# Spare fp16 products on TensorE in the head of a conditioned transformer block

## The chip, the cores and the metric

The kernel runs on one core of one Trainium2 chip. The metric is device time in microseconds (us) of one launch, of which the median over several runs is compared. Lower is better.

## What is computed

The reference is one transformer block behind a rotation that depends on a condition. `x` is 2 x 1024 x 288, `cond` 2 x 288, `P` 288 x 64. Cut to what matters here:

```python
U, _ = jnp.linalg.qr(P)                    # 288 x 64
v = silu(cond) @ W.T + b                   # 2016 angles for each of the two samples
R = expm(skew(v))                          # two 64 x 64 rotations
z = x @ U
x = x + (z @ R - z) @ U.T
sh1, sc1, g1, sh2, sc2, g2 = split(silu(cond) @ w_mod + b_mod, 6)
qkv = (ln(x) * (1 + sc1) + sh1) @ w_qkv + b_qkv
q, k = ln(q, g_q), ln(k, g_k)              # 16 heads of 18
x = x + g1 * (softmax(q k' / sqrt(18)) v @ w_proj + b_proj)
x = x + g2 * (gelu((ln(x) * (1 + sc2) + sh2) @ w1 + b1) @ w2 + b2)
```

Everything up to the rotation of `x` is called the head below. It is a QR factorisation of one tall matrix and two matrix exponentials, so it is a long chain of small steps, and no tile of tokens can start before it is done.

## The kernel before

Each engine has its own program, written out by hand in order, and waits on semaphores for the others. An engine runs its instructions strictly in the order written.

**The head.** The QR of `P` is done by elimination on 64 x 64 matrices that stay in `ps`, the tensor that TensorE writes and the other engines read. There are 64 columns, and `for it in range(D + LAG)` runs 73 steps, numbered 0 to 72. Three things can happen in a step, in this order on TensorE:

- `update_mn(it - LAG)` in steps 9 to 71: two 64-wide products, into M (L987) and into N (L989). They wait for two operands that VectorE builds (`m_step`), and VectorE's next `m_step` reads M.
- `update_z(it)` in steps 0 to 62: one product of 64 x 64 by 64 x 64 into Z (L973), which waits for two operands from VectorE (`z_step`, the last of them written at L1464). VectorE's next `z_step` reads Z.
- one *extra*, by the table `EXTRAS`: a piece of other work of the head. Steps 5, 6 and 8 to 12 hold pieces of `x @ P` for the first sample (L1015), steps 13 to 24 the angles (L1000), 25 to 29 more of `x @ P`, 30, 32 and 34 pieces of the modulation `silu(cond) @ w_mod` (L1094), 31 and 33 the skew matrix, 35 to 62 the terms and products of the exponential (L1054, L1057, L1081 and others) except step 45, and 64 to 72 modulation again. Steps 0 to 4, 7, 45, 61 and 63 hold none.

VectorE runs, in step `it`, first `m_step(it - 9)` (it begins with a reduction at L1476) and then `z_step(it)`. After step 24, 26 and 28 it also adds up columns of the weights `w_qkv` (L1495), for which it waits until those are loaded. In every eighth step it copies the diagonal of Z out for GpSimd.

All operands of these products are fp32. The trace counts each fp32 product as two instructions: the 63 products of L973 stand as x126.

**Loads.** SyncE issues the loads one after another: `P` (needed at once, semaphore `p_loaded`), the condition, `x` transposed for the first sample, the 2.3 MB `W_fold` of the angles with the small `b_fold` behind it (the angles of step 13 wait for both), then `w_mod`, `w_qkv` and the rest.

**From the last step to the first tiles.** E times Winv (L1131), transposes of the modulation rows (L1109, L1112), Winv times FW (L1135), Y (L1141), `x @ P` for the second sample (L1015), and in between the first token tiles: each of the 16 tiles of 128 tokens is rotated (L1147), normalised on VectorE and GpSimd, turned (L1155, L1157), modulated on ScalarE, split into two fp16 parts on ScalarE and GpSimd, and multiplied by the fp16 weights (L1165, L1166: 21 products of 128 x 128 by 128 x 288 for a tile). Attention over 8 groups of heads and the MLP follow; the change doesn't touch them.

`eye2`, 128 x 64 in fp32, holds two unit matrices below each other. GpSimd sets it first of all (L531 to L533) and then raises `eye_ready`. Banks 6 and 7 of `ps` are used by the head in columns 0 to 287 only.

Of the kernel before, what the change touches and what calls it, by code (L numbers as in the profile page):

```python
# [20 lines left out]
F16 = mybir.dt.float16  # L21
# [10 lines left out]
NT = B * TILES  # L32
# [12 lines left out]
LAG = 9  # L45
# [61 lines left out]
def head_extras():  # L107

    at = [[] for _ in range(D + LAG)]

    def place(kind, first, steps):
        for n, it in enumerate(steps):
            at[it].append((kind, first + n))

    place("z0", 0, (5, 6, 8, 9, 10, 11, 12))
    place("angles", 0, range(13, 13 + 4 * NC))
    place("z0", 7, range(25, 30))
    place("lower", 0, (31,))
    place("skew", 0, (33,))
    place("term", 0, range(35, 35 + 2 * (TAYLOR - 1), 2))  # L120
    place("term", TAYLOR, range(35 + 2 * TAYLOR, 35 + 2 * (ROUNDS - 1), 2))
    place("product", 0, range(36, 36 + 2 * ROUNDS, 2))
    place("mod", 0, (30, 32, 34, 64, 65, 66))
    place("mod", 2 * NC, (67, 68, 69, 70, 71, 72))
    return at


EXTRAS = head_extras()


def build(nc, x, x_t, cond_t, P, P_t, W_fold, b_fold, w_mod, b_mod_cols, b_mod, w_qkv, b_qkv, g_q, g_k,
          w_proj, b_proj, w1, b1_cols, w2, b2, out):
    with ExitStack() as ctx:
        def sb(name, shape, dt=F32):
            return ctx.enter_context(nc.sbuf_tensor(name, shape, dt))

        def sem(name):
            return ctx.enter_context(nc.semaphore(name))

        ps = ctx.enter_context(nc.psum_tensor("ps", [P128, 8, 512], F32))  # L140
# [130 lines left out]
        eye2 = sb("eye2", [P128, D])  # L271
# [57 lines left out]
        eye_ready = sem("eye_ready")  # L329
# [10 lines left out]
        z0_psum, z0_ready = sem("z0_psum"), sem("z0_ready")  # L340
# [616 lines left out]
        @block.tensor  # L957
        def _(pe):
            Z, M, N = ps[:, 0, :], ps[:, 1, :], ps[:, 2, :]
            pe.wait_ge(p_loaded, 32)  # L960
            for c in range(NC):
                pe.matmul(Z[0:D, 0:D], P_sb[:, c, :], P_sb[:, c, :], start=(c == 0), stop=(c == NC - 1))
            pe.wait_ge(eye_ready, 1)
            eye = eye2[0:D, :]
            pe.matmul(Z[0:D, D:2 * D], eye, eye, start=False, stop=False,
                      skip_group_check=True).then_inc(z_ready, 1)
# [3 lines left out]
            def update_z(k):  # L970
                pe.wait_ge(zrow_ready, k + 1)
                pe.wait_ge(zcol_ready, k + 1)
                pe.matmul(Z[0:D, k + 1:k + 1 + D], z_col, z_row[:, k + 1:k + 1 + D], start=False, stop=False,  # L973
                          skip_group_check=True).then_inc(z_ready, 1)

            def pivot_column(j):

                pe.wait_ge(r_ready, 2 * j + 1)
                return pe.matmul(M[0:D, D + j:D + j + 1], eye, diag_r[:, j % 2:j % 2 + 1], start=False, stop=False, skip_group_check=True)

            def update_mn(k):
                pe.wait_ge(w_ready, k + 1)
                pe.wait_ge(c_ready, k + 1)
                rows, cols = w_row[:, k % 2, :], m_col[:, k % 2, :]
                if k % BLK == BLK - 1:
                    pivot_column(k // BLK + 1)
                pe.matmul(M[0:D, k + 1:D], cols, rows[:, k + 1:D], start=False, stop=False,  # L987
                          skip_group_check=True).then_inc(m_ready, 1)
                pe.matmul(N[0:D, k + 1:D], rows, cols[:, k + 1:D], start=False, stop=False,  # L989
                          skip_group_check=True).then_inc(n_ready, 1)  # L990
# [50 lines left out]
            def expm_term(n, squaring):  # L1041


                to, j = 3 + (n + 1) % 2, TAYLOR - n
                if n == 0:
                    pe.wait_ge(skew_ready, 2)
                    pe.wait_ge(const_ready, 1)
                if squaring:
                    pe.wait_ge(x_ready, n)
                for b in range(B):  # L1050
                    rows = halves(b)
                    both = ps[rows, to, 0:2 * D].rearrange("p (m j) -> p m j", m=2)
                    if squaring:
                        pe.matmul(both, scaled_i[rows, 0, :], X[rows, (n - 1) % 2, :, :], start=True, stop=False,  # L1054
                                  tile_position=(D * b, D * b), skip_group_check=True)
                    else:
                        pe.matmul(both, scaled_i[rows, j - 2, :], twice(eye2[rows, :]), start=True, stop=False,  # L1057
                                  tile_position=(D * b, D * b), skip_group_check=True)
# [40 lines left out]
            def modulation_columns(n):  # L1099

                r, part = n // 2, n % 2
                rows = 128 if r == 0 else 64
                if n == 0:
                    pe.wait_ge(ident_ready, 1)
                    pe.wait_ge(z0_ready, NT // 4)
                if part == 0:
                    pe.wait_ge(modrow_ready, r + 1)
                    for c in range(2):
                        pe.transpose(ps[:, (5, 3)[r], P128 * c:P128 * c + rows], mod_row[0:rows, r, P128 * c:P128 * c + P128], ident[0:rows, 0:rows])  # L1109
                else:  # L1110
                    for g in range(PARTS):
                        mm = pe.matmul(ps[REM * g:REM * g + REM, (5, 3)[r], 2 * P128:2 * P128 + rows], mod_row[0:rows, r, 2 * P128:H],  # L1112
                                       ident[0:rows, 0:rows], start=True, stop=True, tile_position=(0, REM * g))
                    mm.then_inc(modT_psum, 1)

            extra = {"angles": angles, "z0": head_z0, "lower": lower_half, "skew": skew_matrix,
                     "term": lambda n: expm_term(n, n >= TAYLOR), "product": expm_product, "mod": modulation}

            for it in range(D + LAG):
                if it == LAG - 1:  # L1120
                    pivot_column(0).then_inc(rcol_ready, 1)
                if LAG <= it < D - 1 + LAG:
                    update_mn(it - LAG)
                if it < D - 1:
                    update_z(it)
                for kind, n in EXTRAS[it]:
                    extra[kind](n)
            pe.wait_ge(x_ready, ROUNDS)
            pe.wait_ge(winv_ready, 1)
            for b in range(B):  # L1130
                mm = pe.matmul(ps[0:D, 3, D * b:D * b + D], E[:, b, :], Winv[:, :], start=True, stop=True)  # L1131
            mm.then_inc(k_psum, 1)
            modulation_columns(0)
            pe.wait_ge(k_ready, 1)
            pe.matmul(ps[0:D, 4, 0:B * D], Winv[:, :], FW, start=True, stop=True).then_inc(k_psum, 1)  # L1135
            modulation_columns(1)
# [158 lines left out]
            for g in range(GROUPS):  # L1295
                for v in range(16):
# [6 lines left out]
                    if g > 0 and v in O_PIECES:  # L1303
                        i = O_PIECES[v]
# [661 lines left out]
```

## Time and profile before

| | us |
|---|---|
| median of 3 runs | 549.49 (548.66 to 549.99) |
| time of the profiled execution | 549.21 |
| its span, first to last instruction | 547.5 |
| head, to the first product of the first token tile (L1165) | 117.3 |
| TensorE busy over the span | 526.2 (96%) |
| ScalarE busy | 379.7 (69%) |
| VectorE busy | 316.4 (58%) |

The span is 1.7 us shorter than the time of the same execution. A busy share says only that an instruction was under way: a product that takes twice as long counts twice. So the shares are read by stage, and the durations of single instructions beside them.

### The profile page before, as it was taken

What the parts mean: (1) busy time and instruction counts of PE and PEld (TensorE: products, weight loads), DVE (VectorE), ACT (ScalarE), POOL (GpSimd) and SP (SyncE); (2) the same over time, 40 slices, a digit from 0 to 9 for tenths busy, and PEclk for the clock granted to TensorE, in tenths of its full rate; (3) what the DMA queues carried; (4) which work ended last, traced back from release to release, by engine and by line L of the source; (5) the groups of instructions that cost most, each with busy time, mean ns of one, the idle gap of its engine ahead of it and who ended that gap; (6) DMA issues with size and microseconds to landing.
All of it is one profiled execution on the core that took longest, in us unless ns stands there. A gap on an engine that the chain in (4) does not pass through costs nothing.

```text
span 547.5 us, 11764 instructions
## 1 busy us (share of the span) xinstructions
PE 526.2 (96%) x4330; PEld 285.1 (52%) x4330; DVE 316.4 (58%) x1101; ACT 379.7 (69%) x633; POOL 159.1 (29%) x317
## 2 busy tenths in 40 slices
PE   4999999999998899999999999999999999999997
PEld 3667787566665222323222222222226888888886
DVE  3788887448888823232221317235257888787773
ACT  1002211268876999999999999999998556656553
POOL 5625441147786500000000000002024434444220
PEclk9999999999999999999999999999999999999999
DMA  7949100740000000003000000030001111211100
GB/s 173 221 111 260 40 6 2 31 48 2 1 1 1 2 1 2 1 5 114 2 1 1 1 1 2 1 98 1 2 1 27 46 40 44 36 47 35 35 23 23
DMA packets 20071, 20.39 MB, mean 37 GB/s; under 512 B 11562, under 2 KB 18155, under 8 KB 19724
## 3 DMA queue, kind: packets, MB, share of 16 engines
q1 hardware_dynamic: 20012, 19.61, 16.6%
q8 instruction: 36, 0.59, 0.5%
q14 instruction: 23, 0.19, 0.1%
HBM read 14.29 MB, written 2.36 MB: 30 GB/s over the span
## 4 chain that ended last, share of the span: by engine, by line
PE 48%; ACT 25%; issue 15%; DVE 8%; POOL 2%; DMA 0%; ACTq 0%; SPq 0%; POOLq 0%; DVEq 0%
ACT arena L915 24%; PE ps L1396 9%; PE ps L1407 5%; PE ps L987 4%; PE ps L973 3%; PE ps L1252 3%; PE ps L1165 3%; PE ps L1238 2%; PE ps L1015 2%; PE ps L989 2%; PE ps L1273 2%; PE ps L1397 1%; PE ps L1094 1%; DVE arena L1869 1%; PE ps L1000 1%
## 5 line engine op out<-in xcount | busy, mean ns | idle before, releaser
L915 ACT ACTIVATE arena<-ps 128x1024 f32<-128x1024 f32 x256 | 235.0, 1288 | 0.8 <-PE ps L1238 0.7
L1252 PE MATMUL ps<-arena,v_op 128*32 128x512 f32 x1024 | 136.2, 604 | 0.4 <-ACT arena L915 0.4
L1238 PE MATMUL ps<-arena 64*128 64x512 f16 x512 | 84.7, 384 | 6.0 <-DVE qkn L1585 0.7
L1238 PEld LDWEIGHTS ps<-arena 64*128 64x128 f16 x512 | 20.5, 93 | 94.0 <-ACT arena L915 86.6
L1396 PE MATMUL ps<-arena 128*128 128x256 f16 x432 | 56.6, 272 | 0.5
L1652 DVE COPY o_acc<-ps 128x512 f32<-128x512 f32 x16 | 11.1, 691 | 79.4 <-PE ps L1252 79.4
L1407 PE MATMUL ps<-arena 128*128 128x288 f16 x288 | 56.5, 286 | 0.0
L946 ACT ACTIVATE arena<-ps,b_sb 128x256 f32<-128x256 f32 x72 | 33.3, 463 | 31.4 <-PE ps L1397 31.4
L674 POOL COPY v_op<-v_all 128x576 f32 (+1 forms) x8 | 5.4, 672 | 166.4 <-PE ps L1252 166.4
L1396 PEld LDWEIGHTS ps<-arena 128*128 128x128 f16 x432 | 41.4, 97 | 9.1 <-DVE arena L1870 2.7
L1874 DVE TENSOR_TENSOR arena<-arena 128x256 f16<-128x256 f32 x72 | 35.6, 509 | 17.2 <-ACT arena L949 15.8
L1165 PE MATMUL ps<-arena 128*128 128x288 f16 x192 | 43.3, 292 | 0.7 <-POOL arena L652 0.7
L1407 PE MATMUL ps<-v_all,arena 128*128 128x288 f16 x144 | 41.2, 286 | 0.0
L1252 PEld LDWEIGHTS ps<-arena,v_op 128*32 128x32 f32 x1024 | 20.3, 108 | 39.9 <-issue 38.3
L1609 DVE COPY arena<-ps 128x1024 f16<-128x1024 f16 x16 | 11.0, 690 | 38.0 <-PE ps L1172 38.0
L973 PE MATMUL ps<-z_row,arena 64*64 64x64 f32 x126 | 28.0, 324 | 4.4 <-DVE arena L1464 4.1
L1407 PEld LDWEIGHTS ps<-arena 128*128 128x128 f16 x288 | 28.2, 98 | 6.7
L949 ACT ACTIVATE arena<-arena 128x256 f16<-128x256 f32 x72 | 30.0, 417 | 2.3
L1165 PE MATMUL ps<-wqkv_low,arena 128*128 128x288 f16 x96 | 27.9, 290 | 0.0
L987 PEld LDWEIGHTS ps<-arena 64*64 64x64 f32 x126 | 18.3, 205 | 17.1 <-DVE arena L1484 13.1
L1172 PEld LDWEIGHTS ps<-ident,arena 128*128 128x128 f16 x256 | 14.5, 97 | 24.2 <-issue 23.3
L987 PE MATMUL ps<-arena 64*64 64x63 f32 (+62 forms) x126 | 25.3, 290 | 0.8 <-DVE arena L1488 0.7
(244 smaller groups left out, 928.7 us busy)
## 6 DMA issues: line engine op xcount, KB each, us to landing
arena<-in_W_fold SPq DMA_DIRECT2D x1, 2304.0 KB, 17.8
x_sb<-in_x SPq DMA_DIRECT2D x2, 1152.0 KB, 10.9
out<-arena SPq DMA_DIRECT2D x16, 144.0 KB, 1.8
arena<-in_w_mod SPq DMA_DIRECT2D x1, 1944.0 KB, 27.0
qkn<-in_w SPq DMA_DIRECT2D x1, 1296.0 KB, 6.7
qkn<-in_x_t SPq DMA_DIRECT2D x1, 1152.0 KB, 7.7
v_all<-in_x_t SPq DMA_DIRECT2D x1, 1152.0 KB, 7.8
qkn<-in_w SPq DMA_DIRECT2D x1, 1152.0 KB, 5.7
```

What stands on the lines that cost most here:

```text
L915: act.activation(prob[:, u % 8, :], ps[:, slot:slot + 2, :].rearrange("p a q -> p (a q)"), ACT.Exp, scale=HD ** -0.5).then_inc(exp_done, 1)
L946: act.activation(hid[:, m, :], ps[:, 3 + m % 3, 0:CH], ACT.Gelu_apprx_tanh, scale=1.0 / W_SCALE, bias=b1_sb[:, m:m + 1]).then_inc(h_ready, 1)
L949: act.activation(hid_h[:, m, :], hid[:, m, :], ACT.Copy).then_inc(hh_ready, 1)
L973: pe.matmul(Z[0:D, k + 1:k + 1 + D], z_col, z_row[:, k + 1:k + 1 + D], start=False, stop=False, skip_group_check=True).then_inc(z_ready, 1)
L987: pe.matmul(M[0:D, k + 1:D], cols, rows[:, k + 1:D], start=False, stop=False, skip_group_check=True).then_inc(m_ready, 1)
L1165: pe.matmul(to, xs[:, j, c, :], w[:, c, cols], start=(c == i == 0), stop=False)
L1172: mm = pe.transpose(to[:, P128 * t:P128 * t + P128], qk_split[:, t, a, 2 * h:2 * h + 2, :].rearrange("p e r -> p (e r)"), ident16[:, :])
L1238: mm = pe.matmul(ps[:, 2 * (n % SLOTS) + e, :], qk_op[rows, 1 - g % 2, 1, h, P128 * kt:P128 * kt + P128], qk_op[rows, 1 - g % 2, 0, h, 512 ...
L1252: mm = pe.matmul(ps[32 * h:32 * h + 32, PV, :], v_op[:, g % 2, kt, h, :], prob[:, (2 * w + h // 2) % 8, 512 * (h % 2):512 * (h % 2) + 512] ...
L1396: pe.matmul(to, w[:, c, cols], xs[:, c, :], start=(c == i == 0), stop=False)
L1407: mm = pe.matmul(ps[:, 6 + j, 0:H], h[:, m, tokens], w[:, m, :], start=(m == i == 0), stop=(m == FF - 1 and i == 2))
L1874: dve.tensor_tensor(hid_l[:, m, :], hid[:, m, :], hid_h[:, m, :], ALU.subtract).then_inc(hl_ready, 1)
```

## The change

TensorE gets 72 more products. Each multiplies the 128 x 64 fp32 tensor `eye2`, read as 128 x 128 in fp16, by itself, and adds into columns 384 to 511 of bank 6 or 7 of `ps`, which nobody reads. No other engine gets an instruction or a wait. Their places:

- 14 at the very start, before the wait for `P`. The wait for `eye_ready` moves up in front of them.
- 7 in each of the steps 0 to 4 and 7, which hold no extra.
- 3 in each of the steps 45, 61 and 63, which hold none either. Ahead of the first of them stands a wait for `z0_ready`, which was raised by step 30.
- 5 after the products with Winv (L1131) and 2 after the first transposes of the modulation rows.

```diff
             Z, M, N = ps[:, 0, :], ps[:, 1, :], ps[:, 2, :]
+            eye16 = eye2[:, :].bitcast(F16)
+
+            def spare(bank, times, start=False):
+
+                for i in range(times):
+                    pe.matmul(ps[:, bank, 384:512], eye16, eye16, start=(start and i == 0), stop=False, skip_group_check=True)
+
+            pe.wait_ge(eye_ready, 1)
+            spare(7, 14, True)
             pe.wait_ge(p_loaded, 32)
             for c in range(NC):
                 pe.matmul(Z[0:D, 0:D], P_sb[:, c, :], P_sb[:, c, :], start=(c == 0), stop=(c == NC - 1))
-            pe.wait_ge(eye_ready, 1)
             eye = eye2[0:D, :]
...
+            late = set()
+
+            def late_spare():
+                if not late:
+                    pe.wait_ge(z0_ready, NT // 4)
+                spare(6, 3, not late)
+                late.add(6)
+
             for it in range(D + LAG):
...
                 for kind, n in EXTRAS[it]:
                     extra[kind](n)
+                if not EXTRAS[it]:
+                    spare(7, 7) if it < LAG else late_spare()
...
             mm.then_inc(k_psum, 1)
+            spare(6, 5)
             modulation_columns(0)
+            spare(6, 2)
             pe.wait_ge(k_ready, 1)
```

TensorE's order at the start of the program, before (L962 is P'P, L965 to L968 set up Z, M and N):

```order
L962 MATMUL ps<-arena 64x64 x3
L965 MATMUL ps<-eye 64x64
L967 MATMUL ps<-P_top,eye 64x64
L968 MATMUL ps<-eye,P_top 64x64
L973 MATMUL ps<-z_row,arena 64x64 x6
L1015 MATMUL ps<-qkn,arena 64x128 x2
```

and now. The lines below the new code have moved down by 8 (P'P is L971, `update_z` L981), and L965 is now the line of the spare products:

```order
L965 MATMUL ps<-eye 128x128 x14
L971 MATMUL ps<-arena 64x64 x3
L973 MATMUL ps<-eye 64x64
L975 MATMUL ps<-P_top,eye 64x64
L976 MATMUL ps<-eye,P_top 64x64
L981 MATMUL ps<-z_row,arena 64x64
L965 MATMUL ps<-eye 128x128 x7
L981 MATMUL ps<-z_row,arena 64x64
```

Fourteen spare products now stand in front of P'P, and seven between one update of Z and the next.

TensorE's order behind the last step of the loop, before (L1131 is E times Winv, L1109 a transpose, L1135 Winv times FW):

```order
L1094 MATMUL ps<-arena,silu 32x144 x4
L1131 MATMUL ps<-Winv,qkn 64x64 x2
L1109 MATMUL ps<-ident,o_acc 128x128 x2
L1135 MATMUL ps<-qkn,Winv 64x128
L1112 MATMUL ps<-ident,o_acc 32x128 x3
```

and now (here the lines have moved by 8 to 20: L1102, L1149, L1117, L1155 and L1120 are the same five):

```order
L1102 MATMUL ps<-arena,silu 32x144 x4
L1149 MATMUL ps<-Winv,qkn 64x64 x2
L965 MATMUL ps<-eye 128x128 x5
L1117 MATMUL ps<-ident,o_acc 128x128 x2
L965 MATMUL ps<-eye 128x128 x2
L1155 MATMUL ps<-qkn,Winv 64x128
L1120 MATMUL ps<-ident,o_acc 32x128 x3
```

Seven spare products stand between the products with Winv and the one with FW.

## Rows read from the trace of the kernel before

**Rows 1.** The page, part 2: granted clock in 40 equal slices of the span.

```profile
PEclk9999999999999999999999999999999999999999
```

**Rows 2.** Busy time by stretch: each engine's busy us and instructions, granted clock, DMA share, GB/s.

```profile
60.00:93.00 33.00, 31.43 (x308) 26.94 (x312) 27.46 (x209) 4.58 (x14) 12.89 (x27) 1.00 0.02 4
...
34.00:35.00 1.00, 1.00 (x13) 0.62 (x14) 0.68 (x6) 0.00 (x0) 0.00 (x0) 1.00 0.05 21
...
544.00:545.00 1.00, 0.23 (x2) 0.00 (x0) 0.70 (x2) 0.00 (x0) 0.00 (x0) 1.00 0.00 0
...
546.00:547.00 1.00, 0.00 (x0) 0.00 (x0) 0.00 (x0) 0.00 (x0) 0.00 (x0) 0.72 0.41 148
```

**Rows 3.** Timeline of TensorE around 119 us: start us, duration us, what.

```profile
118.98 0.45 PE L1165 MATMUL ps<-arena 128*128 128x288 f16 x1
119.22 0.45 PE L1165 MATMUL ps<-wqkv_low,arena 128*128 128x288 f16 x1
...
119.87 0.29 PE L1165 MATMUL ps<-wqkv_low,arena 128*128 128x288 f16 x1
119.99 0.29 PE L1165 MATMUL ps<-arena 128*128 128x288 f16 x1
```

**Rows 4.** Groups by line and form, L1147, 60 to 119 us: busy us, mean ns.

```profile
L1147 PE MATMUL ps<-arena 64*128 64x288 f32 x8 | 2.7, 765 | 0.0
```

**Rows 5.** The same group, 121 to 166 us.

```profile
L1147 PE MATMUL ps<-arena 64*128 64x288 f32 x24 | 4.5, 455 | 0.0
```

**Rows 6.** Timeline of all engines, 0 to 9 us.

```profile
1.88 0.10 POOL L533 MEMSET neg_half<- 128x1 f32 x1
...
3.54 0.46 SPq L437 DMA_DIRECT2D bf<-in_b_fold  x1
...
3.56 0.90 PE L962 MATMUL ps<-arena 96*64 96x64 f32 x6 [3.56 <-DMA P_top<-in_P]
...
5.53 0.44 PE L973 MATMUL ps<-z_row,arena 64*64 64x64 f32 x2 [0.23 <-DVE arena L1464]
...
6.62 0.44 PE L973 MATMUL ps<-z_row,arena 64*64 64x64 f32 x2 [0.66 <-DVE arena L1464]
```

**Rows 7.** DMA issues, 0 to 60 us: KB, us from issue to landing.

```profile
bf<-in_b_fold SPq DMA_DIRECT2D x1, 8.0 KB, 17.8
```

**Rows 8.** Timeline: TensorE in steps 13, 29, 40, 64, 71.

```profile
22.25 0.65 PE L1000 MATMUL ps<-arena,silu 96*32 96x128 f32 x8
...
45.06 0.41 PE L987 MATMUL ps<-arena 64*64 64x43 f32 x2
...
60.78 0.40 PE L987 MATMUL ps<-arena 64*64 64x32 f32 x2
...
91.17 0.36 PE L987 MATMUL ps<-arena 64*64 64x8 f32 x2
...
99.52 0.34 PE L987 MATMUL ps<-arena 64*64 64x1 f32 x2
```

**Rows 9.** Timeline: VectorE in steps 24 and 25, 41 and 42.

```profile
37.57 0.73 DVE L1495 TENSOR_REDUCE qkn<-arena 128x32 f32<-128x576 f32 x1
38.23 0.14 DVE L1476 TENSOR_REDUCE pivot<-ps 64x1 f32<-64x2 f32 x1
...
61.22 0.15 DVE L1476 TENSOR_REDUCE pivot<-ps 64x1 f32<-64x2 f32 x1 [0.33 <-PE ps L987]
...
62.48 0.15 DVE L1476 TENSOR_REDUCE pivot<-ps 64x1 f32<-64x2 f32 x1 [0.18 <-PE ps L987]
```

**Rows 10.** Timeline behind the loop: first read of a rotated tile, first turn, first fp16 product.

```profile
107.48 0.46 DVE L1561 TENSOR_TENSOR x_cur<-ps,x_sb 128x288 f32<-128x288 f32 x1 [1.81 <-PE ps L1147]
...
110.71 0.69 PE L1155 MATMUL ps<-ident,xn_c 128*128 128x128 f32 x2
...
117.33 0.42 PE L1165 MATMUL ps<-arena 128*128 128x288 f16 x1
```

**Rows 11.** Timeline of TensorE: fp16 products of 128 x 128 by 128 x 128.

```profile
176.20 1.05 PE L1172 MATMUL ps<-ident,arena 128*128 128x128 f16 x16 [0.39 <-DVE arena L1550]
```

## Prediction

> **What bounds the kernel now.** I read the clock first. The page's row says that TensorE was granted its full clock in every slice [rows 1], and the table by stretch gives 1.00 for the head as well; only behind the last product, which ends in the slice from 544 us, does it fall, to 0.72 for 546 to 547 us [rows 2]. The timeline contradicts that row for the head. The same fp16 product of 288 columns starts every 0.24 us at 119.0 us and every 0.12 us from 119.87 us on [rows 3]. 288 columns in 0.24 us are 1.2 GHz, in 0.12 us 2.4 GHz. The rotation of a tile, the same form on both sides, takes 765 ns before and 455 ns after [rows 4, 5], 0.595 of it. So the head runs at the lower of the two levels up to 119.8 us, and the row shows 1.00 there because no change was recorded.
>
> What the engine did before the clock rose: for 100 us fp32 products, nearly without a pause (31.43 of 33 us busy from 60 to 93 us [rows 2]), and no rise; then 2.4 us of fp16 products of 128 x 128 from 117.33 us on [rows 10], and it rose. Busy time alone doesn't raise it here; these fp16 products did.
>
> The Trainium skill ("TensorE: Matmul & The Clock Gate", section "Seeing it yourself") warns that the recorded clock events can be unreliable and asks to cross-check them. By the clock row alone the head would be at 2.4 GHz already, the change would have nothing to win, and the sum would be that of the fourth rival. Rows 3 to 5 decide against the row.
>
> Then I read what the head waits for, by steps. From step 13 (its extra starts at 22.25 us) to step 71 (99.52 us) the spacings of the M product give: step 29 to 40, 15.72 us for 11 steps, 1.43 each; 40 to 64, 30.39 us for 24, 1.27 each; 64 to 71, 8.35 us for 7, 1.19 each [rows 8]. VectorE is the next limit: 27.46 us busy in 33 us [rows 2], which at 1.27 a step is 1.05 us a step, and it idles 0.18 to 0.33 us for TensorE's product into M [rows 9].
>
> **The change part by part.** Nothing is removed; TensorE alone gets 72 products.
>
> *Their own price.* The nearest row is 16 fp16 products of 128 x 128 by 128 x 128 in 1.05 us at the full clock, 66 ns each [rows 11]; at the low clock twice that, 0.13 us, at least 0.107 (128/288 of 0.24 us). The first 14 can start when the unit matrices are set, at 1.98 us; `P` is there at 3.56 us [rows 6]. At 0.107 they end at 3.48 us and cost nothing, at 0.13 us at 3.8 us and cost 0.3. In the steps 0 to 4 and 7 TensorE sits idle 0.66 us between two updates of Z [rows 6]; 7 products take 0.46 us at the full clock (hidden), 0.75 to 0.92 at the low one (0.1 to 0.26 us late, each time). The groups of 3 take 0.2 us at the full clock, in steps without an extra: nothing. The 7 behind the loop take 0.46 us, partly while ScalarE copies: I charge 0.3 us.
>
> *What the full clock gives*, if it comes and stays. The early steps give little: the angles in step 13 wait for `b_fold`, issued at 3.54 us and landed 17.8 us later, at 21.3 us [rows 6, 7], against 22.25 us now. If TensorE is early, it waits there. From then on VectorE sets the pace: at least 1.05 us a step, by the gaps it now has 1.08 (62.48 - 61.22 - 0.18 us [rows 9]) and the copy of the diagonal in every eighth step. I take 1.12, the value nearest to that step, and keep 1.05 and 1.20 as bounds.
>
> - Step 24: 11 steps of 1.12 from 21.4 us end at 33.7 us, but VectorE's column sum waits for `w_qkv`. The DMA share is down to 0.05 in 34 to 35 us [rows 2], so it lands at about 35.0. The sum now starts at 37.57 and step 25 at 38.23 us; then at 35.0 and 35.7. **2.5 us**.
> - Steps 25 to 41: 38.23 to 61.22 us now [rows 9]; 16 x 1.12 plus two more sums of 0.66 are 19.2 us. **3.8 us**.
> - 24 steps of 1.27 at 1.12: **3.5 us**.
> - The last 7 steps, 1.19, are led by TensorE in turn with VectorE; I take 1.05. **1.0 us**.
> - From 99.52 us to the first read of a rotated tile, 107.48 us [rows 10], TensorE is the pace; 8.0 us times 0.595 [rows 4, 5] save **3.2 us**. The 3.2 us from there to the first turn (VectorE and GpSimd) stay. The 6.6 us from the turn to the first fp16 product save **2.7 us** by the same ratio. The products up to 119.8 us take half of 2.4 us: **1.2 us**.
>
> Sum: 2.5 + 3.8 + 3.5 + 1.0 + 3.2 + 2.7 + 1.2 = 17.9 us, less 0.3: 17.6. What follows moves up as a whole, since no load of the later stages is late. Against the profiled execution's 549.2 us that is 531.6; the median lies 0.3 above that execution: **532 us**. Bounds: with 1.05 a step (47 steps, 3.3 us) and the whole stretch behind the loop halved (3 us more) 525.5; with 1.20 a step and 3 us behind the loop 538.5.
>
> Whether the clock *stays* is not in the trace: it shows no stretch of 64 x 64 fp32 products at 2.4 GHz. So each microsecond of the 17.6 has a lower bound of nothing. For staying speaks that the attention, where fp32 products stand beside fp16 ones, kept it [rows 1], and that the only fall came behind the last product of the program [rows 2]. The groups of 3 stand in the steps with the fewest products. I take it as staying.
>
> **The rivals.**
>
> 1. *It rises and falls back part of the way.* The waits for `b_fold` (1 to 2 us, nothing on TensorE) and `w_qkv` (1.3 us) come only because the steps got faster, and by the rows a clock once lost isn't raised again by these fp32 products. Lost behind step 41 or in the last steps, 6 to 11 us of the sum remain: 538 to 543 us. The Trainium skill (same page, section "HAM oscillation — how this bites in real kernels") describes waits for DMA that put the engine back to the low clock each time. No run here shows it inside a kernel.
> 2. *It falls in the wait of step 13 already.* Then the 0.9 us that the load leaves is all there is, and the late spare products are paid at the low clock (0.3 us, and 0.5 to 0.9 behind the loop): 549 to 550 us, no change.
> 3. *It never rises; slower.* Place: the 0.66 us gap of the steps 0 to 4 and 7. TensorE is in order, so the next update of Z stands behind seven products of 0.107 to 0.13 us: 0.1 to 0.26 us late, six times, which is 0.5 to 1.6 us; with 0 to 0.3 at the start and 0.5 to 1.2 later, 1.0 to 3.1 us: 550.5 to 552.6 us, about 551.3. It decides if these short bursts, with fp32 updates between them, don't raise the clock as the unbroken run of fp16 products from 117.33 us on did [rows 3, 10].
> 4. *The clock row is right*, the head is at 2.4 GHz already and the products are of no use: the 0.3 us that they cost at that clock are added, 549.8 us, no change. Rows 3 to 5 all but exclude it.
>
> **How the numbers follow.** My forecast 0.58, with its own range of 525.5 to 538.5 us. Rival 1: 0.13. Rival 2: 0.10. Rival 3: 0.18. Rival 4: 0.01. A measurement here can tell about 0.2% (1.1 us) from no change. Faster: forecast and rival 1, 0.71. Same: most of rivals 2 and 4 and the cheapest end of rival 3, 0.11. Slower: 0.18. To leave out no more than 2 in 10 the range reaches over rivals 1 and 2 to the low edge of rival 3: 525.5 to 550.5 us.
>
> **What would show it.** The granted clock recorded as risen before 15 us and no fall until the end; the first fp16 product of the tiles at about 101 us instead of 117.3; steps 41 to 64 at 1.1 us with VectorE without idle time; rotations at 455 ns in all the head; TensorE idle before the first angle product at 21.3 us. Wrong it is if the rotations still take 765 ns at 106 us, or if the steps keep 1.27 us at the full clock, which would mean that the round trip and not TensorE's rate sets them.

## The result: 0.4% slower, and the clock never rose in the head

| | before | after |
|---|---|---|
| median of 20 runs | 549.2 us | 551.04 us |
| lowest, highest | 547.69, 551.66 us | 548.13, 553.69 us |
| profiled execution | 549.21 us, span 547.5 us | 550.71 us, span 549.0 us |
| ratio after to before | | 1.0041, 95% interval 1.0028 to 1.0054 |

The forecast of 532 us was wrong, and the time lies just outside its range. What happened is the third rival. The page of the profile of the changed kernel shows full clock in every slice, as [rows 1] did:

```profile
PEclk9999999999999999999999999999999999999999
```

The first change of the clock that this trace records is at 120.89 us, and the rotations of the tiles say what it was ahead of that. By line and form from 60 to 121 us, L1167 (L1147 before) still takes the 765 ns of [rows 4]:

```profile
L1167 PE MATMUL ps<-arena 64*128 64x288 f32 x8 | 2.7, 765 | 0.0
```

The timeline of TensorE at the start (start us, us, what, idle before and its releaser) shows what the spare products (L965) do there:

```profile
2.03 1.68 PE L965 MATMUL ps<-eye 128*128 128x128 f16 x14 [2.03 <-POOL neg_half L533]
3.63 0.90 PE L971 MATMUL ps<-arena 96*64 96x64 f32 x6
...
5.60 0.44 PE L981 MATMUL ps<-z_row,arena 64*64 64x64 f32 x2 [0.23 <-DVE arena L1484]
5.97 0.93 PE L965 MATMUL ps<-eye 128*128 128x128 f16 x7
6.83 0.47 PE L981 MATMUL ps<-z_row,arena 64*64 64x64 f32 x2
```

P'P starts at 3.63 us instead of 3.56. Seven spares, from 5.97 to the next update of Z at 6.83 us, take 0.12 us each, the rate of the lower level. The idle time ahead of the update is gone, and two updates stand 1.23 us apart (5.60 to 6.83) instead of the 1.1 of [rows 6]. By step 9 the delay is 1.41 us:

```profile
17.01 0.44 PE L995 MATMUL ps<-arena 64*64 64x63 f32 x2
...
62.18 0.40 PE L995 MATMUL ps<-arena 64*64 64x32 f32 x2
...
91.21 0.35 PE L995 MATMUL ps<-arena 64*64 64x9 f32 x2
```

(This is the product into M in the steps 9, 40 and 63; step 9 stood at 15.60 us before, as a row under "Undo the early groups" shows, and step 40 at 60.78 [rows 8].) Behind the loop:

```profile
101.03 0.34 PE L995 MATMUL ps<-arena 64*64 64x1 f32 x2
...
103.24 0.72 PE L965 MATMUL ps<-eye 128*128 128x128 f16 x5
```

Step 71 is 1.51 us late (99.52 in [rows 8]). And at the first products of the tiles:

```profile
119.35 0.42 PE L1185 MATMUL ps<-arena 128*128 128x288 f16 x1
...
120.95 0.29 PE L1185 MATMUL ps<-arena 128*128 128x288 f16 x1
```

The first tile product is 2.02 us late (117.33 in [rows 10]): 0.07 at the start, 1.34 in the early steps, 0.10 through the three late groups, 0.51 behind the loop. The full rate begins 1.6 us after that product here, 2.5 us after it in [rows 3]; the products in those 0.9 us take half the time, which gives back 0.45 us. That leaves the 1.5 us by which the spans differ.

### The profile page after: what moved, and what is told of

It reads as the page before. It is cut to its first block, busy times and chain, and to the rows that moved or that the text cites. A ratio compares the mean times of both kernels' runs of the same rounds, so it can differ in the third digit from the quotient of the medians.

```text
span 549.0 us, 11908 instructions
## 1 busy us (share of the span) xinstructions
PE 534.0 (97%) x4402; PEld 291.7 (53%) x4402; DVE 316.7 (58%) x1101; ACT 379.6 (69%) x633; POOL 158.8 (29%) x317
## 4 chain that ended last, share of the span: by engine, by line
PE 51%; ACT 25%; issue 14%; DVE 7%; POOL 2%; ACTq 0%; POOLq 0%; DVEq 0%
ACT arena L915 24%; PE ps L1416 9%; PE ps L1427 5%; PE ps L995 4%; PE ps L1185 3%; PE ps L981 3%; PE ps L1272 3%; PE ps L997 2%; PE ps L1258 2%; PE ps L1023 2%; PE ps L1293 2%; PE ps L965 2%; PE ps L1417 1%; PE ps L1102 1%; DVE arena L1889 1%
## 5 line engine op out<-in xcount | busy, mean ns | idle before, releaser
L981 PE MATMUL ps<-z_row,arena 64*64 64x64 f32 x126 | 28.2, 325 | 0.8 <-DVE arena L1484 0.5
```

## The experiments

Two things had to be told apart: what raises the clock, and what keeps it. The first two kernels put a series of products ahead of P'P and take the spares of the change out of the steps and of the gaps behind the loop. Where only one execution was taken of a kernel, its clock is read from the trace, and its time is no more than a hint.

### What raises it: a ladder of shapes

```diff
-            spare(7, 14, True)
+            spare(7, 1, True)
...
+            fp32_half(64)        # 128 rows, 64 columns
+            fp16_quarter(128)    # 64 rows, 64 columns
+            fp16_half(128)
+            spare(7, 128)
+            fp16_half(200)
+            fp16_quarter(200)
+            fp32_half(100)
+            fp32_quarter(64)
```

> The spare products of the steps and gaps are out; in their place TensorE runs a ladder ahead of P'P: 64 fp32 products of 128x64 by 128x64, 128 fp16 products of 64x64 by 64x128, 128 of 128x64 by 128x128, 128 of 128x128 by 128x128, and then down again: 200 of 128x64, 200 of 64x64, 100 fp32 of 128x64, 64 fp32 of 64x64 by 64x64. Theory A (kind of work: only fp16 products on the whole array raise the clock, and fp32 products on a quarter of it neither raise nor hold it): the first product at the full rate lies in the fourth stage, the clock falls again by the last stage at the latest, and the head behind the ladder runs at the low clock; about 549 + 97 = 646 us. Theory B (the products of the change were of the right kind but too few at a stretch; once risen, the clock is held by fp32 products): it rises in the third or fourth stage and stays until the end, with the head at the full clock: about 549 + 92 - 17 = 624 us. Theory C (any dense work raises it, the head is only too full of waits): it rises in the first stage, at about 8 us.

Measured: 622.68 us (one execution). TensorE's timeline, and the stretches (stretch, its length, busy us and instructions of TensorE, its weight loads, VectorE, ScalarE and GpSimd, granted clock, DMA share, GB/s):

```profile
2.25 9.19 PE L973 MATMUL ps<-eye 128*64 128x64 f32 x128
11.37 7.63 PE L981 MATMUL ps<-eye 64*64 64x128 f16 x128
...
26.17 2.06 PE L985 MATMUL ps<-eye 128*64 128x128 f16 x34 [1.80 <-issue]
```

```profile
2.30:5.60 3.30, 3.30 (x32) 3.30 (x32) 0.00 (x0) 0.21 (x1) 2.79 (x7) 1.00 0.66 148
5.70:11.30 5.60, 5.60 (x99) 5.60 (x97) 0.00 (x0) 0.00 (x0) 2.49 (x5) 1.00 1.06 241
...
47.10:58.30 11.20, 11.20 (x201) 11.11 (x201) 0.00 (x0) 0.00 (x0) 0.00 (x0) 1.00 0.01 3
70.20:77.70 7.50, 7.50 (x128) 7.44 (x128) 0.00 (x0) 0.00 (x0) 0.00 (x0) 1.00 0.01 2
77.80:80.70 2.90, 1.55 (x16) 1.13 (x16) 1.18 (x9) 0.00 (x0) 0.00 (x0) 1.00 0.00 0
80.80:93.00 12.20, 9.30 (x58) 6.17 (x58) 7.56 (x53) 0.28 (x1) 5.16 (x19) 0.50 0.00 1
```

The recorded rise is at 5.62 us, inside the fp32 products: 32 in the 3.30 us ahead of it, 99 in the 5.60 us behind it, 0.10 and 0.057 us each. The 200 fp16 products of 64 rows from 47.10 us on take 11.2 us, 57 ns each, the rate of 2.4 GHz; in the 7.63 us of the first 128 they are 60. So the fp32 products of 128 rows raised it, and every unbroken run of products behind them kept it, 64 rows of fp32 included. Whether fp16 products of 64 rows would have raised it, the ladder doesn't show, since the clock was up when they came. The loop lost it in its second step (recorded fall at 80.71 us), behind 2.90 us of which TensorE is busy 1.55. The reading of [rows 2] in the prediction, that busy fp32 work doesn't raise the clock and fp16 work does, falls: what separates the head from the tiles is not the number format. The time is near the 624 us of theory B by luck: the ladder took less time than priced, because the clock rose in its first part, and the head ran at the low level.

### What raises it: groups of spares among 64-row products

```diff
...
+            mixed(12, 3)     # 12 times: three fp32 products of 64 rows, then 3 spares
+            mixed(10, 7)
+            mixed(8, 12)
+            mixed(6, 20)
+            spare(7, 128)
+            mixed(12, 12)
+            mixed(14, 7)
+            mixed(16, 3)
+            mixed(16, 1)
+            fp32_quarter(64)
```

> The spare products of the steps and gaps are out; ahead of P'P TensorE runs steps of three fp32 products of 64x64 by 64x64 (as a step of the loop has) and k spare fp16 products, without any wait: 12 steps with k=3, 10 with 7, 8 with 12, 6 with 20, then 128 spare products alone, then down: 12 steps with k=12, 14 with 7, 16 with 3, 16 with 1, and 64 fp32 products alone. At the low clock a step takes 0.64 us and 0.12 us for each spare product. Theory A: with k=3 no rise, with k=20 or the 128 alone a rise; on the way down a fall between k=7 and k=0, and a head at the low clock. Theory B: a rise at k=12 to 20 and no fall down to k=0, the head at the full clock (rotations at 455 ns). If even k=3 raises the clock, the share is not what the change lacked, but the waits between its bursts.

Measured: 681.19 us (one execution). From the timeline of TensorE, in which six L977 are the two passes of three fp32 products:

```profile
36.60 0.90 PE L977 MATMUL ps<-eye 64*64 64x64 f32 x6
...
38.73 0.56 PE L977 MATMUL ps<-eye 64*64 64x64 f32 x6
...
109.44 0.56 PE L977 MATMUL ps<-eye 64*64 64x64 f32 x6
...
112.10 0.90 PE L977 MATMUL ps<-eye 64*64 64x64 f32 x6
...
118.42 13.92 PE L977 MATMUL ps<-eye 64*64 64x64 f32 x128
```

TensorE was busy without a pause from 2.2 us on, and the groups of 3 and of 7 ran 33 us at the low level without a rise; it came in the groups of 12 (0.90 us before, 0.56 after 38.7 us). On the way down it lasted through 12, 7 and 3 and was lost among the single ones (recorded fall at 110.23 us). The 64 products of 64 rows at the end, dense for 13.9 us, did not raise it, where those of 128 rows in the ladder did. So an unbroken stream with groups of 3 or of 7 did not raise the clock here, and groups of 3 kept it that had not raised it.

### Undo the early groups

```diff
-                    spare(7, 7) if it < LAG else late_spare()
+                    late_spare() if it >= LAG else None
```

> The change without the 7 products in the steps 0 to 4 and 7; the 14 at the start, the 3 in three late steps and the 7 behind the loop stay. All theories: no rise in the head. If the price of the change lies where its trace shows it, in six steps that wait 0.17 us each behind the seven products, 1.0 to 1.4 us come back: ratio to the kernel before 1.001 to 1.002 against 1.004 of the change. If the price lies elsewhere (behind the loop, or in the later stages), the ratio stays at 1.003 to 1.005.

Measured: 549.56 us (548.35 to 550.93, 12 runs) beside 549.18 for the kernel before (17 runs), ratio 1.0009, interval 0.9995 to 1.0024. Step 9, in the timelines of before and of this kernel:

```profile
15.60 0.47 PE L987 MATMUL ps<-arena 64*64 64x63 f32 x2
```

```profile
15.66 0.47 PE L995 MATMUL ps<-arena 64*64 64x63 f32 x2
```

The step is at 15.66 us instead of 17.01. The early groups cost 1.35 us there and 1.5 us in the medians (551.04 and 549.56, with 549.20 and 549.18 for the kernel before); they are most of the loss, and what is left can't be told from no change.

This kernel's profiled execution shows something else. The order behind the loop is that of the changed kernel, but the recorded rise is at 116.26 us, ahead of the first fp16 product of the tiles; the next two start 0.14 and 0.12 us behind it, at the full rate:

```profile
117.23 0.30 PE L1185 MATMUL ps<-arena 128*128 128x288 f16 x1
```

So the rise at the end of the head, too, needs no fp16 product of a tile: here it came among fp32 transposes of 128 rows and fp32 pieces of `x @ P`.

### A longer start

```diff
-            spare(7, 14, True)
+            spare(7, 64, True)
```

> The change with 64 instead of 14 spare products ahead of P'P, 50 x 0.12 = 6.0 us more at the low clock. Theory A: the clock rises within or just behind them (5 to 10 us), falls back before step 13, and the rest of the head is at the low clock: P'P starts 3 to 6 us late, about 553 to 557 us. Theory B: it rises there and stays; step 13 waits for b_fold at 21.3 us, so that the late start costs little: 531 to 535 us. Theory D (length of the burst does not matter at all): no rise, 551 + 6.0 = 557 us.

Measured: 551.64 us (one execution). TensorE's start, and the stretches:

```profile
2.03 5.32 PE L965 MATMUL ps<-eye 128*128 128x128 f16 x64 [2.03 <-POOL neg_half L533]
```

```profile
5.40:15.50 10.10, 8.22 (x104) 6.29 (x101) 4.27 (x29) 0.00 (x0) 3.04 (x6) 1.00 1.04 228
15.70:24.00 8.30, 8.23 (x57) 5.75 (x57) 5.83 (x42) 0.55 (x2) 5.99 (x21) 0.50 1.01 239
```

Unbroken, the same spares raise the clock (recorded at 5.35 us). It lasts through the steps 0 to 4 with 7 spares each and is lost at 15.6 us, behind the steps 5 and 6, which hold pieces of `x @ P` and no spare. That is theory A, whose 553 to 557 us were too high: P'P starts 3.7 us late (7.28 us), but the steps at the full clock win back some of it. So more is missing from the change than a longer start: the loop doesn't keep what the start gives.

### What keeps it: 3, 5 or 8 spares in every step

These kernels have the long start, at least 3, 5 or 8 spares in every step but step 30 (the other numbers stand in the expectations), and groups in the gaps behind the loop. The loop of the first of the three:

```diff
-                if not EXTRAS[it]:
-                    spare(7, 7) if it < LAG else late_spare()
+                if it < LAG:
+                    spare(7, 7 if not EXTRAS[it] else 3)
+                elif it < 30:
+                    spare(7, 3)
+                elif it > 30:
+                    late_spare(5 if it >= D else 3 if EXTRAS[it] else 5)
...
```

> 64 spare products at the start and 3 in every step but step 30 (7 in the empty ones of the first nine, 5 in empty late ones and behind step 63), 6, 4, 5, 6, 10, 5 and 10 in the gaps behind the loop. Theory: the clock that the long start raised is kept only where every step holds a share of work over all 128 rows. If 3 a step are too few, it falls between step 6 and step 13 as with the long start alone, each further spare is then paid at the low clock (about 0.12 us each where TensorE is the pace): 3 x 50 steps x 0.12 us at the most, 18 us, less what the steps' idle time takes: 552 to 570 us. If 3 are enough, the steps go at 1.05 to 1.15 us and the rotations at 455 ns: 530 to 540 us. Rival (the waits for the loads in steps 13 and 24 decide, not the work in the steps): falls at one of the two waits, 545 to 560 us, with all of these numbers.

> As the kernel with 3 a step, with 5 (8 in empty late ones, 7 behind step 63, 4 more in steps 23 to 25). Theory: 5 spares at the full clock are 0.3 us, which fits the idle time of TensorE in a step paced by VectorE, so steps stay at 1.05 to 1.15 us; if that is enough to keep the clock, 530 to 540 us; if not, 5 x 50 x 0.12 us at the most are paid at the low clock: 555 to 580 us. Rival (the waits decide): falls at the wait of step 13 (21 us) or 24 (35 us), later than in the kernel with the long start alone, and 555 to 580 us.

> As the kernel with 3 a step, with 8 (11 in empty late ones, 10 behind step 63, 4 more in steps 23 to 25). Theory: 8 spares are 0.5 us at the full clock; TensorE has then about 1.1 to 1.2 us of work a step and is the pace beside VectorE; the clock is kept through the loop: 532 to 542 us. If it falls all the same, 8 x 50 x 0.12 us at the most: 570 to 600 us. Rival (the waits decide): the clock record shows the fall at 21 or 35 us, whatever the number.

Measured: 577.58, 584.85 and 604.82 us (one execution each; before 551.75). All three lie above the ranges expected, whose sums price the spares of 50 steps and not those behind the loop. With 3 the clock fell at 15.6 us, as with none:

```profile
5.50:15.60 10.10, 8.68 (x109) 6.55 (x106) 4.33 (x29) 0.00 (x0) 3.04 (x6) 1.00 1.03 225
15.70:34.00 18.30, 18.29 (x144) 11.97 (x145) 10.80 (x78) 0.55 (x2) 9.26 (x29) 0.50 0.97 224
```

Groups of 3 had kept it in the mix, where TensorE never paused; here it is busy 8.68 of 10.10 us. With 5 and with 8 it fell at the same 35.3 us, a time that the rival had named: step 24, the wait for `w_qkv`. But TensorE's timeline shows another stop, first with 5, then with 8:

```profile
31.76 0.43 PE L1008 MATMUL ps<-arena,silu 96*32 96x128 f32 x8
33.40 0.44 PE L965 MATMUL ps<-eye 128*128 128x128 f16 x5 [1.21 <-issue]
...
35.37 0.45 PE L981 MATMUL ps<-z_row,arena 64*64 64x64 f32 x2
```

```profile
31.06 0.32 PE L995 MATMUL ps<-arena 64*64 64x55 f32 x2
33.18 0.32 PE L997 MATMUL ps<-arena 64*64 64x55 f32 x2 [1.81 <-issue]
```

TensorE stood for 1.21 and 1.81 us in different steps and on different lines, and the profile knows no semaphore that it waited for. In both traces 705 records of TensorE (weight loads, products and waits) precede the stop. The ladder has a stop of 1.80 us too, in the middle of dense products that wait for nothing (its row at 26.17 us), and there too 705 precede it. The same count in three kernels points to a place in the instruction stream. The Trainium skill ("Runtime: NRT & Kernel Launch", section "Instruction fetch mechanics") says that each engine's instructions are refilled in blocks over a DMA queue of its own, mostly hidden. The first part fits: the DMA packets of these traces have instruction packets of 16 KB on a queue (8) that is not the one of the loads (1), one of them between 20 and 34 us in either kernel. That the refill was not hidden, 1.2 to 1.8 us, is what these rows add, if that is the stop's cause; no record names it. The kernel before has started 433 by 33 us, its 705th at 48.3 us, and shows no stop of that kind from 25 to 50 us.

### Wider spares: the same work in fewer instructions

One spare instruction now takes up to four units, a unit being the 128 columns of one spare so far.

```diff
-                for i in range(times):
-                    pe.matmul(ps[:, bank, 384:512], eye16, eye16, start=(start and i == 0), ...)
+                for i in range(0, times, 4):
+                    k = min(4, times - i)
+                    pe.matmul(ps[:, bank, 0:P128 * k]..., eye16, repeated(eye16, k), ...)
...
+                    spare(7, 7 if not EXTRAS[it] else 4)      # second kernel: 6
...
+                    late_spare(5 if it >= D else 6 if EXTRAS[it] else 8)   # 7, 8, 10
```

> A spare instruction now takes the unit matrix four times (up to 512 columns), so that the same work needs a quarter of the instructions. 64 units of 128 columns at the start, 7 in each empty step up to 7, then 4 in every step to 29, 6 from 31 on (8 in empty ones, 5 behind step 63), 8, 5, 4, 4, 8, 12, 4 and 12 in the gaps behind the loop. Theory (spares of over 128 rows in every step keep the clock; with 5 and 8 single ones it was lost at 35.3 us because TensorE stood for 1.2 and 1.8 us behind its 704th instruction, waiting for no semaphore): with a quarter of the instructions that stop is gone or later, the clock stays up through the loop, steps take 1.10 to 1.20 us (VectorE), rotations 455 ns; 532 to 541 us. Rival (4 units a step are too few, by what the kernel with 3 showed): falls before step 13, or among the angle steps, with 560 to 575 us. Rival (the stop is a wait for a load, not for instructions): it comes at 31 to 33 us again, and the clock falls at about 35 us; 560 to 575 us.

> As the kernel with wide spares, with 6 units up to step 29, 8 from 31 on (10 in empty ones, 7 behind step 63). Theory: more margin for the clock, but TensorE (0.8 us of its own work beside the angles, and 0.38 of spares) becomes the pace at 1.2 to 1.3 us a step; the clock stays up; 536 to 546 us. Rival (too few units) would still hold here: a fall in the kernel with 4 and none here. Rival (the stop is a wait for a load): falls at about 35 us in both.

Measured: 592.55 and 591.8 us (one execution each; before 549.11), both far above what was expected. Neither kernel shows a stop of over 1 us in the first 60 us, which bears out the instructions as its cause. With 4 units the clock fell at 24.64 us:

```profile
14.00:24.60 10.60, 9.99 (x79) 5.45 (x77) 7.98 (x59) 0.55 (x2) 6.44 (x21) 1.00 1.02 219
24.70:34.00 9.30, 9.30 (x73) 4.72 (x74) 5.37 (x40) 0.00 (x0) 3.26 (x8) 0.50 0.88 225
```

TensorE was busy 9.99 of 10.60 us, with no pause of over 0.25 us, and lost it all the same. With 6 units it held past 35 us and fell at 49.39, behind step 30, the one step that I had left without spares:

```profile
40.00:47.00 7.00, 6.89 (x62) 3.85 (x62) 6.55 (x42) 0.56 (x2) 3.26 (x6) 1.00 0.68 157
47.00:49.30 2.30, 1.78 (x25) 1.08 (x23) 2.25 (x19) 0.16 (x2) 1.04 (x3) 1.00 1.08 200
```

A fall is paid dearly: every later spare runs at the low level, and there TensorE is the pace. In the kernel with 6 units, 8 from step 31 on, the steps 40 to 63 take 2.23 us each instead of 1.26.

### Spares in step 30 too

```diff
+                if it == 30:
+                    spare(7, 6)
...
-                    late_spare(7 if it >= D else 8 if EXTRAS[it] else 10)
+                    late_spare(7 if it >= D else 6 if EXTRAS[it] else 8)
```

> As the kernel with 6 wide units, with 6 units in step 30 too (it had none there, and the clock fell at 49.39 us behind steps 30 and 31), and 6 instead of 8 from step 31 on (8 in empty ones, 7 behind step 63). Theory (each stretch of a few us needs its share of work over 128 rows; the hole in step 30 was what lost it): the clock stays up behind step 30; steps 13 to 29 keep 1.41 us, as measured there, no better than the 1.43 us of the kernel before; steps 31 to 63 take 1.10 to 1.20 instead of 1.27, 3 to 5 us; behind the loop 5 us; the long start costs 1 to 2 us: 540 to 546 us. Rival (the steps with terms and products have too few rows at work for 6 units to keep it): falls between steps 31 and 45 and pays the spares at the low clock: 570 to 592 us.

> As the kernel before it, with 5 units up to step 29 and 7 from 31 on. Theory: 5 units lie between the 4 that lost the clock at 24.64 us and the 6 that kept it to step 30. If they keep it, steps 13 to 29 take about 1.33 us: 538 to 544 us. If not, it falls between 22 and 45 us, and the spares are paid at the low clock: 580 to 595 us.

Measured: 546.57 and 547.64 us, beside 548.52 for before (one execution each), both a little above what was expected. Both kept the clock through the whole head. In the first the rotations take the 455 ns of [rows 5]:

```profile
L1179 PE MATMUL ps<-arena 64*128 64x288 f32 x8 | 1.5, 455 | 0.0
```

Its product into M in the steps 9, 13, 24, 40, 63 and 71, and its first tile product:

```profile
18.66 0.31 PE L1001 MATMUL ps<-arena 64*64 64x63 f32 x2
...
24.16 0.32 PE L1001 MATMUL ps<-arena 64*64 64x59 f32 x2
...
39.37 0.29 PE L1001 MATMUL ps<-arena 64*64 64x48 f32 x2
...
61.32 0.28 PE L1001 MATMUL ps<-arena 64*64 64x32 f32 x2
...
89.83 0.28 PE L1001 MATMUL ps<-arena 64*64 64x9 f32 x2
...
99.27 0.27 PE L1001 MATMUL ps<-arena 64*64 64x1 f32 x2
...
114.23 0.29 PE L1197 MATMUL ps<-arena 128*128 128x288 f16 x1
```

```profile
60.00:93.00 33.00, 32.45 (x368) 19.75 (x367) 27.94 (x214) 4.66 (x14) 13.26 (x27) 1.00 0.02 4
```

Step 9 is 3.06 us later than before (the long start). Steps 13 to 24 take 1.38 us each, 40 to 63 1.24 (in the changed kernel, at the low clock, 1.48 and 1.26). Step 71 is where it was, 99.27 against 99.52 us: the held loop gives back its start and no more. TensorE is busy 32.45 of 33 us, now with spares, and VectorE 27.94, hardly more than the 27.46 of [rows 2]. The gain lies behind the loop: 14.96 us from step 71 to the first tile product instead of 17.81.

The two times hide part of it. The first product of attention, in the first of these kernels and in the kernel before:

```profile
174.64 0.39 PE L1274 MATMUL ps<-arena 64*128 64x512 f16 x2
```

```profile
178.94 0.39 PE L1238 MATMUL ps<-arena 64*128 64x512 f16 x2
```

That is 4.30 us earlier. But in this execution the clock was recorded as low from 177.91 to 184.73 us, inside attention, and 2.65 us of the lead are left at the last product. The second kernel, with 5 units ahead of step 30 and 7 behind, starts attention at 175.26 us, 0.62 us behind the first, and is no better. It loses another 2.1 us in the MLP, in a stop of the same kind as above:

```profile
417.89 0.27 PE L1432 MATMUL ps<-arena 128*128 128x256 f16 x1 [1.90 <-issue]
```

7169 records of TensorE precede it, and also a stop of 1.67 us at 461.98 us in the kernel with 6 units and none in step 30. Around the first of these two, from 412 to 420 us, the trace has three DMA packets, all of instructions. So such a stop needs no loads beside it.

### An earlier start

```diff
+            dve.memset(x_cur[:, 0, 0:256], 1.0).then_inc(hot_ready, 1)
...
-            pe.wait_ge(eye_ready, 1)
-            spare(7, 64, True)
+            pe.wait_ge(hot_ready, 1)
+            for i in range(16):
+                pe.matmul(ps[:, 7, 0:512], hot[:, 0:P128], hot[:, 0:512], start=(i == 0), ...)
+            pe.wait_ge(eye_ready, 1)
```

> The kernel with 6 units in step 30, whose clock stayed up to the end (546.57 us in one run, beside 548.52 for the kernel before). Here the 64 units at the start are read from a tile that VectorE sets at once, instead of the unit matrix that GpSimd has ready at 2.03 us, so they start 0.8 to 1.2 us earlier and P'P with them. Theory (the long start is paid in full, since the held steps of 1.38 us are no faster than their spares let them be, and the gain lies behind the loop): 0.8 to 1.2 us less than that kernel, 545.0 to 546.2 us, faster than the kernel before by 0.4 to 0.9%. Rival (the margin that keeps the clock is thin, and executions differ in where they stand to it): some executions lose it in the loop and take 560 to 595 us; the median is then worse than before's, or the spread tells.

Measured: 545.73 us (12 runs) beside 548.87 (17 runs). Eleven of the executions lie between 543.52 and 548.21 us; the twelfth took 578.29 at a mean granted clock of 0.923. The ratio of the other eleven to the kernel before is 0.9948, interval 0.9927 to 0.997. The start moved as meant:

```profile
1.26 5.79 PE L977 MATMUL ps<-x_cur 128*128 128x512 f16 x16 [1.26 <-DVE x_cur L1478]
```

So this version beats the kernel before by 0.5% in most executions, and the rival has its point: one in twelve, of the same program, took 33 us more. Its mean clock is near that of the kernels that lost the clock in the loop (0.884 to 0.909), but no trace of it was kept, so that it lost the clock there is not shown. The means, 548.2 over all twelve and 548.6 for before, are as good as equal. Whether a little more in every step would make it safe was not tried.

## Why the prediction was wrong

**What bounds the kernel** held as far as the level goes: the head does run at 1.2 GHz where the page shows 1.00, and once it was raised the rotations took 455 ns. The sentence behind it, "Busy time alone doesn't raise it here; these fp16 products did", put the difference in the wrong place. The fp32 products of 128 rows in the ladder raised it, unbroken fp32 products of 64 rows did not in 13.9 us, and in the kernel without early groups it rose 1 us ahead of the first of the fp16 products that the prediction means. The loop's own products use 64 rows or fewer, or 96 rows by 32 or 64 columns; that is what the 31.43 busy us of [rows 2] hide.

**The failed step** is the one from there to the sum: that 14 products at the start and groups of 7 and 3 raise the clock as the unbroken run of fp16 products at 117 us was taken to have done. The prediction named the condition, in rival 3 ("if these short bursts, with fp32 updates between them, don't raise the clock"), and gave it 0.18 with no row for that chance. What the runs show in its place: the spares of the change take 0.12 us each and the rotations still 765 ns, the sign of being wrong that the prediction named, so the clock never rose in the head, while 64 spares in place of the 14, the only edit, raised it at 5.35 us. A row pointed there: [rows 3, 10] show 2.4 us of nothing but fp16 products ahead of the rise, and the change has 1.7 us of them and then fp32 products.

Why the five groups of 7 in the steps 0 to 4 did not raise it either stays open. The mix with groups of 7 is no full answer. It has 7 spares in 1.69 us, between three fp32 products, and did not raise the clock in 17 us; the changed kernel has 7 in 1.27 us, between single ones. Its spares are as close as those of the mix with groups of 12 (12 in 2.23 us), which did raise it, yet there was no rise in the 6.3 us from 5.6 to 11.9 us.

**"I take it as staying"** would have failed too. With the clock raised, the loop loses it in the first steps without spares (15.6 us), and 3 in every step did not keep it even to there. Its reason that attention kept the clock held in the execution that it read and not in others (177.91 to 184.73 us above). A busy TensorE is no assurance either: at 9.99 of 10.60 us it was lost. The rivals 1 and 2 looked for the fall in waits for DMA. The Trainium skill ("TensorE: Matmul & The Clock Gate", section "HAM oscillation — how this bites in real kernels") puts it there as well; no fall in the loop of the head came in such a wait in these runs. Two came 2 us behind the stop after 705 records, the others in steps with few spares or none.

**The sum**, 17.6 us, was too large even for a held clock. The forecast let VectorE set the pace at 1.12 us a step; the spares that keep the clock take the time that it saves, and the steps stay at 1.24 to 1.38. Whether a loop without spares would run at 1.12 us at the full clock, no run shows, since none kept it without them. Over steps 9 to 71 the held loop saves 3.3 us (80.6 instead of 83.9), where the forecast had 10.8. Behind the loop it saves 2.85 of the 5.9; the 57 units of spares that stand there would take about 3.2 us at 57 ns each, an estimate from the ladder.

**The prices** of the spares were right: 0.12 us each (0.107 to 0.13), 1.34 us in the six early steps (0.5 to 1.6), 0.07 at the start (0 to 0.3), 0.61 later (0.5 to 1.2), of which 0.51 behind the loop and 0.10 for the groups of 3, which the sum of the forecast had put at nothing. Their total of 2.0 us stands in the 1.0 to 3.1 of rival 3. That its 551.3 us comes so near to the 551.04 measured is in part luck: 0.45 us came back because the clock rose sooner after the first tile product, which no rival had.

## What to carry to other kernels

Ahead of filling an engine's gaps to raise its clock, look at what the engine did just before it rose in the trace, and ask whether the filling makes the same stretch unbroken, over as many rows, or only adds bursts between the products that did not raise it; and look at more than one execution, since the same order showed the rise ahead of that stretch once. Then price the keeping apart from the raising: spares that keep the clock in every step stand in the same queue as the work, and in a loop whose TensorE is nearly full they take back what the clock gives. Whoever relies on a clock kept by a narrow margin should time many executions, since one that loses it pays for all later spares at half rate.

## What the hardware showed unasked

- In these streams less kept the clock than raised it: groups of 3 spares among 64-row products did not raise it in 15 us, and kept it for 12 us once it was up; dense 64-row fp32 kept it for 7.5 us and did not raise it in 13.9.
- TensorE can stop for 1.2 to 1.9 us with no semaphore to wait for, at the same place of its instruction stream in different kernels: in three behind 705 of its records, during the first loads, in two behind 7169, with hardly any DMA under way.
- The clock can fall for a moment at the start of attention, in one execution and not in another: from 177.9 to 184.7 us in the first kernel with spares in step 30, not at all in the second. In the kernel without early groups it was low from 181.1 to 184.5 us:

```profile
181.20:184.40 3.20, 2.96 (x14) 0.44 (x14) 2.42 (x3) 2.94 (x4) 2.97 (x5) 0.50 0.01 3
```
